# Sparse attention's residual added in PSUM by TensorE and written by ScalarE, and a layernorm with another order of variances, reciprocals and spread products

## The edit

In sparse attention a second matmul, of the identity and the old `h`, accumulates onto the output product, and ScalarE, one step after it has made `oc`, writes the sum with the bias to `h`. VectorE's instruction for it is gone. In the layernorm the four `means` of a unit are issued in two halves with the variances of the unit before between them; the variances then also come ahead of the spread of the unit before that. Each spread product waits for the multiplication that frees its own accumulator, in place of all four. The reciprocal of the last unit is made ahead of the scaling of the last but one.

```diff
@@ def layernorm, TensorE
-                def means(u):
-                    for k in range(PAIRS):
+                def means(u, some):
+                    for k in some:
...
                 def spread(u):
                     pe.wait_ge(rstd_made, unit0 + u + 1)
-                    if u:
-                        pe.wait_ge(normed_made, pair0 + PAIRS * u)
                     for k in range(PAIRS):
+                        if u:
+                            pe.wait_ge(normed_made, pair0 + PAIRS * (u - 1) + k + 1)
                         rows = slice(k * ROWS, (k + 1) * ROWS)
                         mm = pe.matmul(rstd_ps[k][:, 0:N], core.first_row[rows, :], std[u][rows, :], start=True, stop=True)
                     mm.then_inc(spread_made, 1)
 
                 for u in range(UNITS + 2):
                     if u < UNITS:
-                        means(u)
+                        means(u, range(0, 2))
+                    if 1 <= u <= UNITS:
+                        variances(u - 1)
+                    if u < UNITS:
+                        means(u, range(2, PAIRS))
                     if u >= 2:
                         spread(u - 2)
-                    if 1 <= u <= UNITS:
-                        variances(u - 1)
@@ def layernorm, VectorE
                 if UNITS > 1:
                     centre(1)
+                reciprocal(0)
                 for u in range(UNITS):
-                    reciprocal(u)
                     if u + 2 < UNITS:
                         centre(u + 2)
+                    if u + 2 == UNITS:
+                        reciprocal(u + 1)
                     scale(u)
+                    if u + 2 < UNITS:
+                        reciprocal(u + 1)
@@ def sparse_attention, TensorE
                 def product(b):
                     pe.wait_ge(oc_made, b + 1)
-                    pe.matmul(o_ps[b % 2][:, PADSEQ:PADSEQ + SEQ], W[tag + "_wo"][:], oc[b % 2][:], start=True, stop=True).then_inc(y_made, 1)
+                    y = o_ps[b % 2][:, PADSEQ:PADSEQ + SEQ]
+                    pe.matmul(y, W[tag + "_wo"][:], oc[b % 2][:], start=True, stop=False)
+                    pe.matmul(y, W["ident"][:], core.h[:, b * SEQ:(b + 1) * SEQ], start=False, stop=True).then_inc(y_made, 1)
@@ def sparse_attention, ScalarE
-                for d in range(STEPS + 5):
+                for d in range(STEPS + 6):
...
                         act.activation(oc[b % 2][:], o_ps[b % 2][:, 0:SEQ], ACT.Identity, bias=W[tag + "_bv"][:, 0:1]).then_inc(oc_made, 1)
+                    if ends(d - 5):
+                        b = (d - 5) // G
+                        act.wait_ge(y_made, b + 1)
+                        act.activation(core.h[:, b * SEQ:(b + 1) * SEQ], o_ps[b % 2][:, PADSEQ:PADSEQ + SEQ], ACT.Identity,
+                                       bias=W[tag + "_bo"][:, 0:1]).then_inc(h_made, 1)
@@ def sparse_attention, VectorE
-                for d in range(STEPS + 6):
+                for d in range(STEPS + 1):
...
-                    if ends(d - 5):
-                        b = (d - 5) // G
-                        ve.wait_ge(y_made, b + 1)
-                        h_b = core.h[:, b * SEQ:(b + 1) * SEQ]
-                        ve.scalar_tensor_tensor(h_b, o_ps[b % 2][:, PADSEQ:PADSEQ + SEQ], W[tag + "_bo"][:, 0:1], h_b,
-                                                ALU.add, ALU.add).then_inc(h_made, 1)
```

## What the kernel has to compute

```
def _layernorm(x, axis=-1, eps=1e-05):
    m = jnp.mean(x, axis=axis, keepdims=True)
    v = jnp.var(x, axis=axis, keepdims=True)
    return (x - m) / jnp.sqrt(v + eps)
...
def _L2_ffn_ref(x, pos_w, pos_b, qkv_w, qkv_b, wo_w, wo_b):
    N, M, DIM, HEADS, TOPK = (4, 512, 128, 8, 16)
    ...
    logits = jnp.einsum('bmd,bpd->bmp', qd * scale, kd)
    _, idx = lax.top_k(logits, TOPK)
    gather = jax.vmap(lambda t, i: t[i])
    k_sel = gather(k, idx)
    v_sel = gather(v, idx)
    attn = jax.nn.softmax(jnp.einsum('bmd,bmkd->bmk', q * scale, k_sel), axis=-1)
    out = jnp.einsum('bmk,bmkd->bmd', attn, v_sel)
    out = out.reshape(n, h, m, d).transpose(0, 2, 1, 3).reshape(n, m, c)
    return out @ wo_w.T + wo_b
...
    h = h + _L2_ffn_ref(_layernorm(h, axis=-1), ...)
```

## The kernel as it stood

| | |
|---|---|
| median of 3 executions | 2109.81 us |
| profiled execution, its time and its span | 2110.14 us, 2108.4 us |
| mean granted TensorE clock, share of full speed | 0.936 |
| busy over the span: VectorE, TensorE, ScalarE, GpSimd | 1597.6, 1575.2, 1356.9, 614.6 us |
| sparse attention's main loop | about 1368 to 1656 us of the span |
| VectorE idle before the layernorms' multiplications (L414), put down to the spread products (L348) | 10.3 us in `a_ln`, 9.7 in `f_ln`, 3.3 in `m_ln` |
| VectorE's write of `h` at the end of each sequence (L928) | 32 times, median 432 ns |
| ScalarE's read of the same bank into `oc` (L868) | 32 times, median 372 ns |

### Profiler output for the unedited kernel

How to read it: one execution, slowest core, us unless ns; L and a number is a source line. 1 busy time by engine, 2 the same in 40 slices (tenths; PEclk the granted TensorE clock), 3 DMA queues, 4 the chain that set the end, 5 groups by cost and what they waited for, 6 DMA issues and landing times. The chain is left out here.

```text
span 2108.4 us, 42022 instructions
## 1 busy us (share of the span) xinstructions
PE 1575.2 (75%) x14796; PEld 1101.3 (52%) x14796; DVE 1597.6 (76%) x4102; ACT 1356.9 (64%) x3342; POOL 614.6 (29%) x914
## 2 busy tenths in 40 slices
PE   3699996997655555555557797876667699999985
PEld 1488883443522222222224464755555478888873
DVE  4656667998879888998874756899999645556656
ACT  1258873444049999999994212499999456666643
POOL 2135554443220000000002301266666323333322
PEclk8799998998779999999998998899999799999997
DMA  5000002000000000000000000000000000000001
GB/s 158 5 8 16 14 10 100 30 31 1 1 6 2 1 1 1 1 1 1 1 1 1 1 2 1 6 10 10 10 10 9 1 1 1 1 1 1 1 1 44
DMA packets 29008, 26.63 MB, mean 13 GB/s; under 512 B 11170, under 2 KB 23120, under 8 KB 28672
## 3 DMA queue, kind: packets, MB, share of 16 engines
q1 hardware_dynamic: 27360, 22.26, 3.5%
q0 software_dynamic: 864, 1.43, 0.3%
q10 hardware_dynamic: 576, 0.26, 0.0%
HBM read 16.96 MB, written 2.34 MB: 9 GB/s over the span
## 5 line engine op out<-in xcount | busy, mean ns | idle before, releaser
L1458 PE MATMUL f_sum_ps<-f_value,f_cols 128*32 128x282 f32 x4096 | 271.8, 406 | 226.2 <-ACT f_value L1474 226.2
L1458 PEld LDWEIGHTS f_sum_ps<-f_value,f_cols 128*32 128x32 f32 x4096 | 121.5, 110 | 376.4 <-ACT f_value L1474 279.5
L1474 ACT ACTIVATE f_value<-f_sin_at 128x4512 f32<-128x4512 int16 x64 | 252.7, 3948 | 3.0 <-DVE f_sin_at L1500 3.0
L1474 ACT ACTIVATE f_value<-f_cos_at 128x4512 f32<-128x4512 int16 x64 | 252.6, 3947 | 0.0
L1492 DVE TENSOR_SCALAR f_angle<-normed,f_scale,f_shift 128x2256 int16<-128x2256 f32 x128 | 180.1, 1450 | 0.6 <-PEq L318 0.6
L804 PE MATMUL f_s_ps<-f_k_all,f_qbd 128*128 128x141 f32 x576 | 95.8, 304 | 91.7 <-ACT f_prob L881 88.1
L1998 ACT ACTIVATE a_prob<-a_s_ps,a_negmax 128x141 f32<-128x141 f32 x288 | 105.3, 375 | 76.6 <-DVE a_negmax L2033 74.4
L1382 POOL TENSOR_TENSOR h<-h,normed 128x1128 f32<-128x1128 f32 x2 | 5.1, 2565 | 503.7 <-ACT normed L1478 503.7
L1876 POOL TENSOR_TENSOR a_prob<-a_prob,a_rinv 128x384 f32<-128x384 f32 x96 | 79.5, 828 | 248.1 <-DVE a_rinv L2045 248.1
L804 PEld LDWEIGHTS f_s_ps<-f_k_all,f_qbd 128*128 128x128 f32 x576 | 76.9, 194 | 114.0 <-ACT f_prob L881 71.0
L1500 DVE TENSOR_SCALAR f_sin_at<-f_angle 128x4512 int16<-128x4512 int16 x64 | 85.4, 1335 | 43.0 <-ACT f_value L1474 42.6
(11 more groups left out here) (381 smaller groups left out, 4488.5 us busy)
## 6 DMA issues: line engine op xcount, KB each, us to landing
m_w<-in_m_w SPq DMA_DIRECT2D x16, 256.0 KB, 2.9
m_share<-expert_share SPq DMA_DIRECT2D x8, 512.0 KB, 8.9
f_qbd<-f_q_all SPq DMA_DIRECT2D x256, 8.8 KB, 1.8
a_qbd<-a_q_all SPq DMA_DIRECT2D x128, 17.6 KB, 1.9
out_h<-h SPq DMA_DIRECT2D x4, 564.0 KB, 2.8
tok_x<-in_x SPq DMA_DIRECT2D x4, 512.0 KB, 13.0
h<-in_txt POOLq DMA_DIRECT2D x1, 1232.0 KB, 12.3
w_f_we<-in_f_we SPq DMA_DIRECT2D x1, 1024.0 KB
```

The costliest lines, as they stand in the source:

```text
L1458: mm = pe.matmul(sum_ps[j % 2][q][32 * p:32 * (p + 1), 0:N], cols[:, j, r, cs], value[a % 3][:, i, t0:t0 + N], start=(r == 0 and cs == 1), ...
L1474: act.activation(value[a % 3][:], at[k % 2][:], ACT.Sin, bias=-math.pi, scale=STEP).then_inc(value_made, 1)
```

## Measured

Run time went up by 0.98%.

The changed kernel is slower: 2132.6 us (median of 4 executions, 2129.18 to 2133.09) against 2109.6 us, a ratio of 1.0098 (95% interval 1.0081 to 1.0115), or 23 us more.

The account below looks back on a forecast made before the run. VectorE, busy 240.0 us of 240, was taken to set the pace in sparse attention's loop. Savings of 8 us there and 14 us in seven layernorms summed to 22 us, giving 2088 us, range 2082 to 2097.

Parts of the forecast that it names:

- ScalarE holding up the sparse loop: Sparse attention: ScalarE waits for the accumulated product, delaying VectorE 1 us per sequence; 32 us lost, 2128 us; slower 0.02.
- The layernorm term: Seven layernorms: 2.3 us saved at each end, 0.3 us lost at the start, net 2.0 us each, 14 us.
- One wait of 1.44 us: Layernorm's end: VectorE waits 1.44 us twice, for spreads of units 2 and 3; about 0.6 us would stay, saving 2.3.
- The delay of the first reciprocal: Layernorm's start: variances between the means delay ScalarE's centring and so the first reciprocal, by an estimated 0.3 us.
- The sparse term: Sparse attention's loop: one VectorE instruction fewer per sequence, 32 x 0.27 = 8.6 us off, counted as 8 us.

## Looking back

### Why the prediction was wrong

Forecast were 2088 us (2082 to 2097) and a faster kernel with a chance of 0.95; measured were 2132.6 us. Main cause: in the retrieval loop of stage a2, which the diff does not touch, TensorE's granted clock fell to half, 1.2 GHz, for some 82 us (from 1222.2 to about 1304 of the span), and the stage took 199.5 us in place of 167.2. That is +32.3 us, more than the whole net loss of 23 us. All else together is about 9.4 us faster.

**The step that failed: the sum was made of the stages that the diff touches, each at the clock that it had before.** The forecast had no term for an untouched stage. It gave the slower outcome a chance of 0.02, and by another way, ScalarE holding up the sparse loop. But the kernel before already had that stage on an edge: its loop starts 0.0 us from a rise of the clock, with two idle stretches of TensorE (0.30 and 0.66 us) around its first matmuls. The new layernorm shifted the work ahead of it against the clock, and the loop then started 0.4 us behind the rise. In the table a filler matmul is a product that nobody reads; eight of them stand just ahead of the loop and two in each of its sequences, where nothing else is said:

| kernel | clock full from | loop's first matmul | behind the rise | clock then | retrieval stage, us |
|---|---|---|---|---|---|
| before | 1219.2 | 1219.14 | 0.0 | stays full | 167.2 |
| changed | 1218.8 | 1219.21 | 0.4 | falls at 1222.2, back near 1304 | 199.5 |
| sparse part alone | 1217.7 | 1217.80 | 0.1 | stays full | 167.0 |
| layernorm part alone | 1216.5 | 1217.03 | 0.5 | falls at 1220.0, back near 1302 | 199.4 |
| before, one filler matmul more ahead of the loop | 1218.7 | 1219.14 | 0.4 | falls at 1222.1, back near 1304 | 201.3 |
| changed, one filler matmul fewer ahead of the loop | 1216.8 | 1216.87 | 0.1 | stays full | 165.3 |
| changed, four fillers in each of the loop's first six sequences | 1217.0 | 1217.41 | 0.5 | falls at 1220.4, back at 1230.6 | 172.4 |
| changed, mean products of a unit together | 1213.3 | 1214.31 | 1.0 | stays full | 165.5 |

Two runs show that this is the cause and not the layernorm's work. The kernel before, with nothing but one more filler matmul of 0.47 us ahead of the loop, lost as much (2143.1 us, ratio 1.0154). The changed kernel, with one such matmul fewer, took 2096.9 us (ratio 0.9943, 0.9913 to 0.9974). The traces speak for a lag that the code sets, and not an accident of one execution. The first filler starts 4.0 to 4.1 us ahead of the rise in the three kernels with the old layernorm and 3.5 to 3.6 us ahead in the four with the new one (2.5 with the mean products together), although the changes of the clock sit elsewhere in the span in each: TensorE's first matmul starts at 18.57 or 18.58 us in all eight traces, and the clock's first fall comes at 37.70 to 40.13 us. And the three kernels that lost the clock for 82 us took over 2129 us in all four of their executions each.

The edge shows in the kernel before as well. Two of its 24 executions took 2134.04 and 2148.47 us with a granted clock of 0.920 and 0.914, against about 2109 us and 0.936; the loss has the size of this one, but no trace of them was kept, so that it is the same loop is not shown. What is not shown either is the rule: the last line of the table starts latest and keeps its clock, with fillers running at full clock for 0.7 us behind the rise, so the lag by itself is not what decides.

The Trainium skill (TensorE: Matmul & The Clock Gate, "What's actually happening") says that the gate watches how busy TensorE has been, and that its timing runs free of the kernel's start. The traces agree with the second: with one more filler matmul in the kernel before, the changes of the clock up to the loop all came 0.46 us earlier, from the first at 37.70 us on, some 1180 us ahead of that filler. With the first it agrees only in part: TensorE shows 60.00 us busy of 60 at half clock, and more matmuls per sequence did bring the clock back after 10 us. The same page ("Seeing it yourself") warns that the clock events of a trace can be unreliable and asks to cross-check them. Here the durations bear them out: the same 16 products take 0.57 us before and 0.94 us after, and 632 matmuls fit where 1070 did.

**The layernorm term, 14 us, was too large by a factor of four.** The forecast had 2.0 us for each layernorm of four units. Measured from the first root to the last multiplication, the seven of them save 3.5 us in all: f3 went from 23.14 to 22.35 us and f2 from 23.14 to 22.34, while a3, which had the half clock for its first 4.8 us in place of 1.6, went from 23.82 to 24.06. In f2 and f3 the clock was full for at least the first 14.5 us before and after. Each saves 0.8 us, and the 1.2 us that are missing have three parts:

- At the end 1.9 us are saved, not 2.3. One wait of 1.44 us went as forecast. The other was to shrink to about 0.6 us, by a share of the four products' time. It stayed at 1.39 us (in a3): four products issued together take 1.32 us, and the last product, which starts 0.06 us after the multiplication that it waits for, takes 1.30 us by itself. The four had run at the same time, so a quarter of their time was not the price of one. The other 0.4 us came from VectorE's instructions following one another without a break.
- The delay of the first reciprocal by the variances between the means is 0.66 us (4.81 to 5.47 us after the first root), not 0.3. With the means together again it was 4.80 us.
- In the middle another 0.43 us are lost (from the first reciprocal to the third, 8.47 us before and 8.90 after), which the forecast left out. With the means together it was 8.65 us, so 0.25 us of it are due to the split and 0.18 to the rest of the new order.

Together 1.9 - 0.66 - 0.43 = 0.8 us. With the mean products together the layernorm f3 took 21.42 us, so the rest of the new order is worth 1.7 us and the split of the means gives half of it back. In a0 and a2, where the end ran in part at full clock before, it saved only 1.2 to 1.3 us. The layernorm of one unit (a1), forecast to cost nothing, took 11.1 us in place of 9.4 at a lower clock.

**The sparse term was right for the steady loop.** The forecast took the price of VectorE's instruction from start to start, 0.27 us, and not from its duration of 0.43 us. In the steady loop `h` was written every 9.20 us before and every 8.86 to 8.94 us after, mostly 8.93, which is the 0.27 us less for a sequence. From the first write to the 29th the loop took 249.6 us in place of 257.6. The whole stage gained less, 361.3 us in place of 368.0, of which 0.8 us are the layernorm's: its last three sequences took 22.6 us in place of 20.5. With the sparse part alone they took 20.7 us and the stage 358.4, so the 2 us are not the price of the new instruction; what lengthened them was not traced further. ScalarE was forecast to stay just below VectorE and did, 231.2 us of 240 against 240.0; its new instruction costs 0.34 us from start to start (forecast 0.3) and waited for nothing, so the way to a slower kernel that the forecast named did not happen.

**Elsewhere the clock gave something back.** The stage of wide attention is 3.6 us shorter, though its layernorm is 0.2 us longer and nothing else of it is changed. The 20 us behind its layernorm had a granted clock of 0.62 before and 0.80 after; that this is the cause was read from the traces and tried in no run:

```profile
1681.80:1701.80 20.00, 15.43 (x90) 14.25 (x91) 3.24 (x6) 7.54 (x20) 1.81 (x8) 0.62 0.00 1
```

```profile
1709.10:1729.10 20.00, 15.19 (x109) 13.83 (x110) 4.98 (x13) 9.35 (x26) 3.04 (x10) 0.80 0.00 1
```

### What to carry to other kernels

A program whose TensorE clock changes often can have stages on an edge, and an edit anywhere ahead of one can be worth more than what it saves: before a verdict on a change, cut the span into stages, compare the granted clock of each, and take the change's own worth from stages at the same clock. Where a loop can be thrown to half clock by its start, try making it dense enough to come back (two more filler matmuls in each of six sequences cut the time at half clock from 82 to 10 us). A shift of half a microsecond helps only until the next edit ahead of the loop; that the denser loop holds for other starts was not tried. Price an instruction on a full engine from start to start, and a matmul that is taken out of a group that ran together by its own time from start to end (1.30 us here), not by its share of the group's (1.32 us for four).

### What was not expected of the hardware

- The retrieval loop, with TensorE busy 60.00 us of 60.00, stayed at half clock for 82 us, and the same loop stayed at full clock when it was entered 0.4 us earlier against the clock's rise. In no trace did it fall once it was past its first few microseconds at full clock.
- One spread product took 1.30 us at half clock, and four on different row groups, issued together, took 1.32 us.
- The instant at which the clock may change is not set by the work: it sat 0.46 us earlier in one execution than in another from the first change on, over the same instructions.
- The recorded duration of an instruction is not its price: MATCH_REPLACE8 of the sparse loop shows 0.37 us before and 0.29 us after, while its starts are 0.27 to 0.28 us apart in both.

```profile
1508.01 0.37 DVE L899 MATCH_REPLACE8 f_left<-f_top,f_s_ps 128x141 f32<-128x141 f32 x1
...
1508.29 0.37 DVE L899 MATCH_REPLACE8 f_left<-f_top,f_s_ps 128x141 f32<-128x141 f32 x1
```

```profile
1529.58 0.29 DVE L913 MATCH_REPLACE8 f_left<-f_top,f_s_ps 128x141 f32<-128x141 f32 x1
...
1529.86 0.29 DVE L913 MATCH_REPLACE8 f_left<-f_top,f_s_ps 128x141 f32<-128x141 f32 x1
```
